# Rows quantised through a PSUM bank, and one block of W2 turned again by TensorE

### Which function is being tuned?

```python
def quant(t, rows):                    # the 1x128 or 128x128 blocks' largest value maps to 448, then fp8 e4m3
    ...                                # and the scale is multiplied back
x = x + einsum('emk,enk->emn', quant_1x128(layernorm(x)), quant_128x128(ctx))     # (4, 512, 512) each
z = layernorm(x)
hidden = silu(einsum('bsd,hd->bsh', z, W1)) * einsum('bsd,hd->bsh', z, W3)        # H = 2048
x = x + einsum('bsh,dh->bsd', fwht(hidden), W2)                                   # Walsh-Hadamard along H
```

### Which lines change?

Six things change together.

- Of the four blocks of W2, the last (`AGAIN` = 3) no longer goes through DRAM. Its mixing matmuls take the data as the stationary operand, which turns the result; after the copy TensorE turns it a second time with strided columns, ACT copies it into `stage`, and it is folded first. DRAM holds three blocks.
- The exponent pass of `quantise` writes to a PSUM bank (`ps_u` in the first batch, `ps_x` afterwards) instead of to `mb`, the next pass reads it there, and the scaling factors lie in PSUM too.
- The calls ahead of the first gate phase stand in another order on PE, ACT, DVE and GpSimd, and products begin before the last mixing.
- DVE takes over the placing of the last four folds (`place_late`) and the stores of all the low halves of z (`store_low_z`) from ACT. Both had been ACT's, but for one store.
- The pieces of W1 and W3 for j = 1 are loaded ahead of the turned rows, and the block 0 read moves from ACT's queue to SP's.
- The load of the third batch's context moves from step j = 8 to step j = 13 of SP's list.

```diff
-    FOLDS = [(0, 0), (0, 1), (1, 0), (1, 1), (0, 2), (1, 2), (0, 3), (1, 3)] + [
-        (dc, n) for dc in (2, 3) for n in range(4)]
+    AGAIN = KC - 1
+
+    LATE = HC - 4
+    FOLDS = [(dc, n) for dc in range(AGAIN, KC) for n in range(4)] + [(dc, n) for dc in range(AGAIN) for n in range(4)]
+    NA = 4 * (KC - AGAIN)
...
-        y1 = [cols(h_hi_f32, dc * 2048, 2048) for dc in range(2)] + [
-            w2s[:, 10 + 4 * r:14 + 4 * r, :].rearrange("p c n -> p (c n)") for r in range(2)]
+        y1 = [w2s[:, 10 + 4 * r:14 + 4 * r, :].rearrange("p c n -> p (c n)") for r in range(2)] + [
+            cols(h_hi_f32, r * 2048, 2048) for r in range(2)]
+
         y2 = [cols(y, 0, 2048).rearrange("p (n k) -> p n k", n=4)
-              for y in (cols(h_lo_f32, 1024, 2048), cols(x_sb, TI * D, 2048))] + [
-            w13_f32[:, 4 * r:4 * r + 4, 512:1024] for r in range(2)]
...
-        junk_first = zt[:, 0, :]
-        junk_second = cols(h_lo, 0, S)
+        junk_first = cols(h_lo, (HC - 4) * S, S)
...
+
+        ctx_factors = ps_x[:, 1, NG:2 * NG]
+        x_factors = ps_x[:, 1, 2 * NG:3 * NG]
...
-                if dc >= 2:
-
-                    sp.wait_ge(w2_turned, 4 * (dc - 1))
+                if dc == 2:
+
+                    sp.wait_ge(w2_turned, 4)
...
-            for w in range(2):
-                load_w13(0, w)
+            for j in range(2):
+                for w in range(2):
+                    load_w13(j, w)
             for u in range(NQ):
                 turn_q(0, u)
-            read_mixed(1)
-            for w in range(2):
-                load_w13(1, w)
-            read_mixed(2)
-            read_mixed(3)
+                if u == TI + 1:
+                    read_mixed(0)
+            for dc in range(1, AGAIN):
+                read_mixed(dc)
...
-                if j == 8:
+                if j == HC - 3:
                     load_ctx(2)
...
+                if t // 4 < AGAIN:
+                    last = nc.tensor.matmul(ps_g[:, t % 2, :], had[:], stage[t % 2], start=True, stop=True)
+                else:
+
+                    for k in range(4):
+                        last = nc.tensor.matmul(ps_g[:, t % 2, k * P:(k + 1) * P], cols(stage[t % 2], k * P, P), had[:],
+                                                start=True, stop=True)
+                last.then_inc(w2_mixed, 1)
+
+            def turn_again(f):
+                if f < NA:
+                    dc, n = FOLDS[f]
+                    pe.wait_ge(w2_stored, 4 * dc + 4)
+                    pe.wait_ge(w2_staged, HC + f - 1)
+                    for k in range(4):
+                        last = nc.tensor.transpose(
+                            ps_d[:, f % 2, k * P:(k + 1) * P],
+                            y1[dc][:, 4 * n + k::HC], eye32[:])
+                    last.then_inc(w2_turned, 1)
...
-                if n == 0:
+                if f < NA:
+                    pe.wait_ge(w2_staged, HC + f + 1)
+                elif n == 0:
                     pe.wait_ge(perm_in[dc], 16)
                 if f == 0:
                     pe.wait_ge(had2_done, 1)
+                    pe.wait_ge(v_done, NQ)
                 if f >= 2:
-                    pe.wait_ge(w2_placed, f - 1)
-                nc.tensor.matmul(ps_u[:, f % 2, :], had2[:], y2[dc][:, n, :],
+                    pe.wait_ge(*((w2_placed, f - 1) if f < LATE + 2 else (late_placed, f - LATE - 1)))
+                nc.tensor.matmul(ps_u[:, f % 2, :], had2[:], stage[f % 2] if f < NA else y2[dc][:, n, :],
...
                 if b == 0:
-                    pe.wait_ge(zt_stored, 2 * TI - 1)
-                    pe.wait_ge(last_stored, 1)
+                    pe.wait_ge(zt_stored, TI)
+                    pe.wait_ge(zlo_stored, TI)
                     pe.wait_ge(side_scaled, KC)
-                    pe.wait_ge(w2_placed, HC)
+                    pe.wait_ge(w2_placed, LATE)
+                    pe.wait_ge(late_placed, HC - LATE)
...
+            product(0, 0)
             mix_w2(HC - 1)
-            for g in range(4):
-                product(0, g)
+            turn_again(0)
+            product(0, 1)
+            turn_again(1)
+            product(0, 2)
             fold_w2(0)
+            turn_again(2)
+            product(0, 3)
+            fold_w2(1)
+            side_product(0, 0)
+            turn_again(3)
             product(0, 4)
-            fold_w2(1)
+            fold_w2(2)
+            turn_again(4)
+            side_product(0, 1)
             product(0, 5)
-            side_product(0, 0)
-            side_product(0, 1)
+            fold_w2(3)
+            turn_again(5)
+            side_product(0, 2)
             product(0, 6)
-            fold_w2(2)
+            side_product(0, 3)
             product(0, 7)
-            side_product(0, 2)
-            fold_w2(3)
+            fold_w2(4)
+            turn_again(6)
             product(0, 8)
-            side_product(0, 3)
-            for g in range(9, 12):
-                fold_w2(g - 5)
-                product(0, g)
-            for f in range(7, 10):
-                fold_w2(f)
+            fold_w2(5)
+            turn_again(7)
+            product(0, 9)
             turn_first_z(0)
+            fold_w2(6)
+            product(0, 10)
+            fold_w2(7)
+            product(0, 11)
+            fold_w2(8)
+            fold_w2(9)
             fold_w2(10)
+            turn_first_z(1)
             fold_w2(11)
-            turn_first_z(1)
             fold_w2(12)
             fold_w2(13)
             turn_first_z(2)
             fold_w2(14)
+            fold_w2(15)
             turn_first_z(3)
-            fold_w2(15)
...
-                if t >= 2:
+                if t >= HC + 2:
+                    act.wait_ge(w2_folded, t - HC - 1)
+                elif t >= 2:
...
-            def read_first():
-                act.wait_ge(perm_out[0], 16)
-                nc.scalar.dma_start(y2[0], mixed_dram[0].rearrange("(q n k) d -> q n (k d)", n=KC, k=KC)).then_inc(
-                    perm_in[0], 16)
-
             def place_w2(f):
                 dc, n = FOLDS[f]
                 act.wait_ge(w2_folded, f + 1)
-                if dc == 0 and n >= 2:
-                    act.wait_ge(perm_out[n], 16)
+                if f in (2, 3):
+
...
-                for s in range(2 if i < TI - 1 else 1):
-                    act.wait_ge((zhi_turned, zlo_turned)[s], i + 1)
-                    nc.scalar.copy(zt[:, s * KC:(s + 1) * KC, i * P:(i + 1) * P],
-                                   blocks(z_turn(ps_d, s))).then_inc(zt_stored, 1)
+                act.wait_ge(zhi_turned, i + 1)
+                nc.scalar.copy(zt[:, 0:KC, i * P:(i + 1) * P], blocks(z_turn(ps_d, 0))).then_inc(zt_stored, 1)
...
+            def stage_again(f):
+                if f < NA:
+                    stage_w2(HC + f)
+
             for t in range(HC):
                 stage_w2(t)
                 if t:
                     store_w2(t - 1)
-                if t in (4, 8, 12):
+                if t in (4, 8, 12) and t // 4 <= AGAIN:
                     write_mixed(t // 4 - 1)
-                if t == 3:
-                    for i in range(TI):
-                        normalise_x(0, i)
-                if t == 14:
-                    read_first()
+                if 4 <= t < 8:
+                    normalise_x(0, t - 4)
+                if t in (12, 14):
+                    norm_w13(0, junk_first, (t // 2 - 6,))
             store_w2(HC - 1)
-            write_mixed(3)
-            norm_w13(0, junk_first)
+            stage_again(0)
+            stage_again(1)
+            high_w13(0)
             place_w2(0)
+            stage_again(2)
             place_w2(1)
-            high_w13(0)
             scale_side(0, 0)
+            stage_again(3)
+            place_w2(2)
+            stage_again(4)
             scale_side(0, 1)
-            place_w2(2)
+            place_w2(3)
+            stage_again(5)
+            high_first_z(0)
+            norm_w13(1, junk_first)
             scale_side(0, 2)
-            norm_w13(1, junk_first)
-            place_w2(3)
             scale_side(0, 3)
-            for f in range(4, 7):
-                place_w2(f)
-            high_first_z(0)
-            for f in range(7, 9):
-                place_w2(f)
+            place_w2(4)
+            stage_again(6)
+            place_w2(5)
+            stage_again(7)
+            store_first_z(0)
+            place_w2(6)
+            place_w2(7)
+            high_w13(1)
+            place_w2(8)
             high_first_z(1)
             place_w2(9)
-            high_w13(1)
-            store_first_z(0)
             place_w2(10)
+            store_first_z(1)
             place_w2(11)
-            store_first_z(1)
             high_first_z(2)
             high_first_z(3)
-            place_w2(12)
-            place_w2(13)
+            norm_w13(2, junk_first)
             store_first_z(2)
-            place_w2(14)
-            norm_w13(2, junk_second)
             store_first_z(3)
```

(140 more changed lines are left out.)

1 line of the change is left out of this document (removed).

### What does the profiler show before the change?

How to read it: one execution, slowest core, us unless ns; L and a number is a source line. 1 busy time by engine, 2 the same in 40 slices (tenths; PEclk the granted TensorE clock), 3 DMA queues, 4 the chain that set the end, 5 groups by cost and what they waited for, 6 DMA issues and landing times.

```text
span 597.3 us, 7107 instructions
## 1 busy us (share of the span) xinstructions
PE 560.9 (94%) x2530; PEld 253.6 (42%) x2530; DVE 350.0 (59%) x815; ACT 210.4 (35%) x389; POOL 117.6 (20%) x105
## 2 busy tenths in 40 slices
PE   2876899989999999999999999999999999999997
PEld 1432344433434444444444444444444444444443
DVE  6987689878788748776663167876751122222101
ACT  1766877897553211332221022332130122222000
POOL 1763513311106015430000034510000000000000
PEclk9898999998999999999999999999999999999999
DMA  8999967999201421210013031000022000000000
GB/s 283 289 205 312 328 141 169 213 236 232 60 1 34 100 89 35 66 41 2 0 20 86 19 99 26 19 18 2 0 50 74 19 0 2 1 0 1 18 19 35
DMA packets 87763, 49.91 MB, mean 84 GB/s; under 512 B 65712, under 2 KB 74160, under 8 KB 87472
## 3 DMA queue, kind: packets, MB, share of 16 engines
q1 hardware_dynamic: 79328, 44.22, 29.0%
q10 hardware_dynamic: 8400, 5.24, 3.3%
HBM read 25.33 MB, written 8.39 MB: 56 GB/s over the span
## 4 chain that ended last, share of the span: by engine, by line
PE 78%; DVE 6%; ACT 5%; DMA 5%; issue 2%; SPq 2%; POOL 0%; ACTq 0%; DVEq 0%
PE ps_d L507 24%; PE ps_g L456 24%; PE ps_u L456 23%; PE ps_g L396 2%; DVE wn L1006 2%; PE ps_x L436 2%; DMA h_lo<-w_mixed_dram 1%; PE ps_d L388 1%; DMA ring<-in_L_ffn_W_dram 1%; DMA w<-in_L_ffn_W_dram 1%; DMA w<-wn 1%; PE ps_u L406 1%; ACT wn L620 1%; DVE x_sb L947 1%; SPq L294 1%
## 5 line engine op out<-in xcount | busy, mean ns | idle before, releaser
L456 PE MATMUL ps_g<-zt,w 128*128 128x512 f16 x768 | 177.9, 382 | 4.4 <-DMA w<-wn 2.8
L456 PE MATMUL ps_u<-zt,w 128*128 128x512 f16 x768 | 176.2, 379 | 0.0
L507 PE MATMUL ps_d<-w2s,h_hi 128*128 128x512 f16 x512 | 152.2, 379 | 3.5 <-issue 1.8
L456 PEld LDWEIGHTS ps_g<-zt,w 128*128 128x128 f16 x768 | 75.4, 98 | 97.3 <-DMA w<-wn 3.8
L456 PEld LDWEIGHTS ps_u<-zt,w 128*128 128x128 f16 x768 | 75.0, 98 | 90.8 <-DVE ps_d L1019 0.8
L507 PE MATMUL ps_d<-w2s,h_lo 128*128 128x512 f16 x256 | 97.0, 379 | 0.0
L1019 DVE SCALAR_TENSOR_TENSOR ps_d<-hid,hid_sc,ps_u 128x512 f32<-128x512 f32 x64 | 48.1, 752 | 73.5 <-PE ps_u L456 60.0
L686 ACT CAST h_hi<-ps_d 128x512 f16<-128x512 f32 x64 | 37.4, 584 | 151.7 <-DVE ps_d L1019 151.7
L679 ACT ACTIVATE hid<-ps_g,silu_sc 128x512 f32<-128x512 f32 x64 | 43.7, 683 | 97.9 <-PE ps_g L456 97.9
L507 PEld LDWEIGHTS ps_d<-w2s,h_hi 128*128 128x128 f16 x512 | 49.5, 98 | 65.2 <-issue 5.3
L786 POOL TENSOR_TENSOR zb<-zb,mb 128x512 f32<-128x512 f32 x28 | 37.4, 1336 | 151.2 <-DVE mb L892 143.6
(11 more groups left out here) (106 smaller groups left out, 393.4 us busy)
## 6 DMA issues: line engine op xcount, KB each, us to landing
ring<-in_L_ffn_W_dram SPq DMA_DIRECT2D x32, 256.0 KB, 3.5
ctx_sb<-in_ctx_dram SPq DMA_DIRECT2D x16, 256.0 KB, 4.1
x_sb<-in_x_dram SPq DMA_DIRECT2D x16, 256.0 KB, 3.8
w<-in_L_ffn_W_dram SPq DMA_DIRECT2D x16, 256.0 KB, 6.8
out_dram<-x_sb SPq DMA_DIRECT2D x16, 256.0 KB, 2.0
w_mixed_dram<-h_hi ACTq DMA_DIRECT2D x2, 1024.0 KB, 5.9
w_mixed_dram<-w2s ACTq DMA_DIRECT2D x2, 1024.0 KB, 11.5
w<-w_mixed_dram SPq DMA_DIRECT2D x2, 1024.0 KB, 8.4
```

The lines of the kernel that those rows point to most:

```text
L456: last = nc.tensor.matmul(bank, w13[:, w, wt, j * P:(j + 1) * P], zt[:, z, :], start=n == 0, stop=n == 3 * KC - 1)
L507: last = nc.tensor.matmul(ps_d[:, i % 2, :], ht[:, at:at + P], cols(w2s_f16, (2 * c + s) * D, D), start=n == 0, stop=n == 3 * HC - 1)
```

### What were the times without the change?

| | |
|---|---|
| three runs | 603.68, 602.47, 601.95 us; median 602.47 |
| the profiled execution | 599.12 us, span 597.3 us |
| busy share of the span | PE 94%, DVE 59%, ACT 35%, POOL 20% |
| mean granted clock of TensorE | 0.991 |
| busy us of 40 to 50 us | PE 5.82, DVE 6.75, ACT 3.33; granted clock 0.87 |
| busy us of 50 to 60 us | PE 6.61, DVE 7.51, ACT 9.17; clock 0.96 |
| busy us of 60 to 70 us | PE 8.99, DVE 7.40, ACT 8.85; clock 1.00 |
| busy us of 70 to 80 us | PE 7.40, DVE 5.79, ACT 9.18; clock 1.00 |
| busy us of 200 to 500 us | PE 298.7 of 300, clock 1.00 |
| traffic written to and read from `w2_mixed_dram` | 4 blocks of 1024 KB each way |

### What was expected?

TensorE, busy almost without a gap from 200 us, could gain only ahead of the first gate phase and at gaps inside it: 602.5 - 5 (start) - 1.5 (context load) = 596 us, range 592.0 to 600.5 us.

### Faster or slower?

About level: a run takes 0.47% more time than it did.

The changed kernel takes 603.44 us (median of 12 runs, 601.57 to 607.34) beside 601.25 us for the kernel before (12 runs, 596.29 to 603.84). The ratio is 1.0047, with a 95% interval of 1.0026 to 1.0068: slower by about 2.8 us, where 6.5 us less were forecast.

What follows compares the result with a forecast made beforehand.

Steps and rivals of the forecast that it cites:

- The folding begins with the block that stays on the chip, at about 43 us.: Start: folding of W2 begins with the on-chip block at about 43 instead of 46.5 us, while other blocks land.
- 70 to 71 us: Start: the first gate phase begins at 70 to 71 us instead of 75.44, a gain of 5 us.
- The wait for W2's block from DRAM: Start: TensorE waits 8.57 us from 37.90 us on for W2's first block to come back from DRAM.
- the relief of ACT: Start, from 50 us: four placings and three stores of z leave ACT, some 4.3 us in its full stretch.
- 3 to 5 us less on DVE before 40 us, which lets products start a little earlier.: Start: exponent passes through PSUM at 0.6 us flat save DVE 3 to 5 us, part of the same 5 us.
- the reading of the 1.38 us passes: Start: the long exponent passes, 1.38 us at worst, are those that run beside a GpSimd instruction.
- the average of 0.784 us: Start: mean length of exponent passes before the change, against 0.6 us flat estimated through PSUM.
- In later batches the passes become longer by some 0.2 us, off the path.: Later batches: exponent passes through PSUM lengthen by some 0.2 us, without being on the path.
- its way to the slow side: First gate phase: 16 passes longer by 0.2 us and products' wait delay DVE; start gains nothing, 606 us; slower 0.05.
- The context load, moved, should return about 1.5 us.: Gate phase: moving the third context load from TensorE's 2.7 us wait at 129.77 us returns about 1.5 us.
- the products' wait for the last quantised row: First gate phase: part of the slow case, delaying DVE where it is over 90% busy; no separate size given.

### Why was the prediction wrong?

**The main cause.** The change took 0.47% more time instead of 1.1% less because two of its parts cost 1.14% together, where the rest of it gained 0.67%. One is the place of the first product of quantised rows in TensorE's program; the other is the quantising of the later batches through PSUM. With that product (and the two that follow it) put behind W2's first turnings and fold the kernel ran at 0.9994 of the time before, with the later batches' exponents put back to SBUF at 0.9990, with both at 0.9933 (0.9910 to 0.9957), 597.2 us. Even so 0.67% is some 4 us, not the 6.5 us of the forecast; that 597.2 us lies so near to 596.0 is partly luck, since the kernel before ran at 600.6 us beside it and not at 602.5. The steps that failed are these.

**"The folding begins with the block that stays on the chip, at about 43 us."** It began at 47.67 us. The forecast took the new order as free and read only when W2's data would be there. The first product, `product(0, 0)`, stands ahead of the last mixing in TensorE's program. That product needs the turned x rows, whose transfer landed at 42.05 us. In the kernel before, the same product stood behind the last mixing, which ended after 41 us, so the transfer cost no wait. In the changed kernel TensorE sat still for 5.3 us, with the last mixing, and the turnings and the fold that follow from it, held behind the product, and then ran at half its clock: the granted clock of 42 to 47 us is 0.50, which is 1.2 GHz of 2.4. The eight mixing matmuls that took 1.06 us at 35.75 us took 1.91 us at 42.46 us. With the product behind W2's work the fold began at 41.13 us, the clock of 40 to 50 us was 1.00 and the gate phase started at 73.27 us instead of 77.46. (In another execution of the same start, without this repair, it was 76.25 us, so 3 to 4 us is what the repair is worth.) The Trainium skill, TensorE: Matmul & The Clock Gate, section "What's actually happening", states that the clock has these two levels and that the lower one is what an idle engine falls back to; by that, the trace agrees.

**"70 to 71 us" for the gate phase's start.** In the four kernels with the product put behind W2's work it was 72.7 to 73.5 us. Two readings were off. The wait for W2's block from DRAM was read as 8.57 us, which is the length of the transfer; TensorE, which had other work to do meanwhile, sat idle for it for 2.3 us. So the fold, which was to begin 3.5 us sooner, began 5.4 us sooner in the mended order (41.13 for 46.52 us), but the gate phase only 2.2 us sooner. The other, and the term that was mis-sized, is the relief of ACT: the seven copies taken from it (four placings, three stores of z) went to DVE, where they take 4.0 us (four of 0.68 and three of 0.415), and the forecast never added them up there. From 50 to 73 us DVE was busy for 16.1 us in the kernel before, and for 21.3 to 21.7 of 23 us in all four, where ACT fell from 21.0 to 15.4 to 16.1. Busy us of PE, its weight loads, DVE, ACT and GpSimd in that stretch, before and with both repairs:

```profile
50.00:73.00 23.00, 17.59 (x70) 7.30 (x69) 16.14 (x53) 21.01 (x49) 13.19 (x11) 0.98 0.97 313
```

```profile
50.00:73.00 23.00, 17.46 (x65) 7.18 (x63) 21.69 (x60) 16.14 (x37) 13.47 (x11) 0.93 0.70 193
```

The full engine was exchanged for another, and 2 to 3 us were gained of 5. That DVE bounds this stretch is read from its load and not shown by a run of its own: TensorE also waits 2.3 to 2.7 us in it for the low halves of z that GpSimd makes, and no run changed that.

**"3 to 5 us less on DVE before 40 us, which lets products start a little earlier."** The length of a pass was forecast at 0.6 us and is 0.69 us; the reading of the 1.38 us passes was right, since none is left, and the 16 passes of the start take 11.1 us for 14.5, a saving of 3.4 us. But the average of 0.784 us hid two kinds of pass, those beside GpSimd, which shrink, and those of 0.427 us, which grow, and the two of the first x row are of the second kind. With nothing at all through PSUM, and the order mended, the kernel ran at 0.9943, beside 0.9933 with the first batch through PSUM: no difference that is clear of noise. And the kernel before with PSUM quantising alone, where DVE finished its start passes 3.5 us earlier, began to fold when it had (46.4 us), since TensorE waited for W2's block from DRAM, and started its gate phase at 77.8 us. The time won was slack. The changed kernel does not even win it for the last x row: its new order puts scales of W1 and W3 (`scales_w13`) ahead of that row, DVE sits idle for 1.9 us there until ACT has the norms, and the last exponent pass begins at 39.6 us, where it began at 37.9 us before and at 35.1 us with PSUM alone. The Trainium skill gives a reason for these lengths: VectorE: DVE Perf Modes, section "Why PSUM operands drop a tier", says that an fp32 pass with a PSUM operand loses the mode that reads a tensor over both SBUF ports. The Trainium skill, SBUF — State Buffer, section "Who interferes with whom", says that a pass in that mode and a GpSimd instruction exclude each other for the whole instruction. The trace agrees, with 0.43 us, 0.69 us and 1.38 us for the same 128x512 tile.

**"In later batches the passes become longer by some 0.2 us, off the path."** They became longer by 0.27 us, and in the first gate phase DVE is on the path. DVE's share there (72.5 us of 82, for 68.6 before) looks like slack, but the weights of each step pass through DVE in the order of its program, behind the passes of that step, and leave it too late for the transfer that turns them. These rows of the chain that led to the long wait of the kernel before show it, an exponent pass of a quantised row ahead of the weights `wn`:

```profile
125.55 0.44 DVE mb L889
...
128.80 0.68 DVE wn L1006
```

TensorE's waits for weights rose from 2.8 to 4.4 us and the phase from 89.7 to 91.7 us. With only the later batches' exponents back in SBUF it was 89.9 us, and the whole kernel 0.57% faster. The forecast had this mechanism as its way to the slow side, sized it at 16 passes of 0.2 us, and gave it 5%. It took DVE to be over 90% busy there; it was 84% busy before, and its list still set when the weights left. PSUM quantising added alone to the kernel before cost 0.78% (0.56 to 1.00%).

**"The context load, moved, should return about 1.5 us."** The load stood beside the wait in SP's list, and that was taken for the whole cause. Put back to its old place in the kernel with both repairs, it brought a wait of 1.6 us back to that place, but the other waits shrank: their sum rose from 1.7 to 2.2 us, the gate phase by 0.3 us, and the ratio went from 0.9933 to 0.9947, which is within the noise. The forecast took a single wait for time that can be had whole. The lists of DVE bound the same weights: 3.7 us more of DVE work made the waits 1.6 us longer with the load already moved. The wait of 2.7 us in the kernel before also cost 1.7 us at half the clock behind it (12 matmuls in 4.45 us for 2.76), which neither the wait of 1.6 us nor the six short ones did.

**A cost that the sum leaves out.** The forecast names the products' wait for the last quantised row, but in the gate phase. It falls in the first down phase, which takes 1.6 us more. Of these 1.0 us is the wait of the first product for that row, which the shared PSUM bank asks for, and the rest falls at its beginning, where the clock of 170 to 180 us is 0.90. No run took that wait away, so it is in all of the numbers above; whether the product could go without it once nothing is in PSUM wasn't tried.

**What was right:** that nothing from the second gate phase on would change (384.8 and 384.9 us), that the chip-held block of W2 removes the wait for DRAM, and that the parts other than PSUM and the place of that product are a gain: 0.9943 (0.9923 to 0.9964) with those alone. Which of these parts gains it was not tried.

### What carries over to other kernels?

On an engine that runs in order, moving an instruction forward moves its latest operand forward too: before a matmul is put ahead of others, compare the landing of everything it waits for with the end of what it overtakes, and count the clock that an idle TensorE may lose. A pass that avoids a conflict by a slower form should be priced instance by instance, at the places where the conflict does occur and where it doesn't, and used only at the first. When work is moved off a full engine, add it to the load of the engine that takes it in the same stretch.

### What did the runs show of the hardware?

- A `tensor_scalar` pass of DVE over 128x512 fp32 takes 0.427 us from SBUF to SBUF when GpSimd does not hold it up, up to 1.38 us beside a GpSimd instruction of 1.27 us, and 0.691 to 0.696 us in all 64 instances of the changed kernel, in which PSUM is its input or output.
- The transfer that turns a 128x512 fp16 tile from SBUF to SBUF was issued in 1.2 to 3.4 us and landed 2.6 to 9.3 us after its issue in the start, where the DMA engines are full; the wait that it caused was 5.3 us in one execution and 2.8 us in another with the same start. So 2.5 us of such a wait are chance, and a place in the program should not rest on them.
- An idle stretch of TensorE of 5.3 us was followed by a granted clock of 0.50 over the next 5 us, and one of 2.7 us by 12 matmuls in 4.45 us for 2.76; behind one of 1.6 us 12 took 2.76 us.
